# A selective-scan layer on one core: each engine's work on a chunk reordered as a pipeline over two chunks, and the gated output transposed in fp32

## The diff under test

The gated output z gets an fp32 tile of its own. TensorE transposes it in fp32 (four transposes in place of eight in fp16) into a PSUM bank of its own; ScalarE takes the high half straight from PSUM and VectorE subtracts it there for the low half, where before the split came ahead of the transposes and VectorE copied the result. The weighted x has its own tile, and so has the square. The lists of ScalarE, VectorE, GpSimd and TensorE are reordered: x, dt*x, the weighted x, the scaled state, the carried y and the masked products of chunk k+1 are made during chunk k, and TensorE begins a chunk with three to four half units. Convolutions, weight splits and evacuations are placed one by one; per tile the convolutions stand at c = 0 (one), c = 1 (three) and c = 2 (two). In the diff, lines of the old lists that only went elsewhere are left out, as are most placements of side work.

```diff
+        wx = sb("wx", [P, GC])
...
-        z16 = sb("z16", [P, 2, GC], F16)
+        z = sb("z", [P, GC])
+        square = sb("square", [P, GC], F16)
...
-        ps = [ctx.enter_context(nc.psum_tensor(f"m_ps{i}", [P, 512], F32)) for i in range(7)]
-        p_proj, p_out, p_x, p_misc, p_y, p_v = ps[0:2], ps[2], ps[3], ps[4], ps[5], ps[6]
+        ps = [ctx.enter_context(nc.psum_tensor(f"m_ps{i}", [P, 512], F32)) for i in range(8)]
+        p_proj, p_out, p_x, p_misc, p_y, p_v, p_zT = ps[0:2], ps[2], ps[3], ps[4], ps[5], ps[6], ps[7]
...
-        p_zT = p_x[:].bitcast(F16).rearrange("p (h i t) -> p h i t", h=2, i=XT)
...
+            def x_out(k):
+
+                act.wait_ge(xtr_done, k + 1)
+                at_least(act, ydx_done, k)
+                nc.scalar.activation(xs[:], p_x[:], ACT.Copy).then_inc(xs_ready, 1)
...
+            def wx_out(k):
+
+                act.wait_ge(wx_done, k + 1)
+                at_least(act, snew_done, k)
+                nc.scalar.activation(wx16[:, 0, :], wx[:], ACT.Copy).then_inc(wx_high, 1)
...
+            def squares(k, c):
+
+                act.wait_ge(y_done, k + 1)
+                nc.scalar.activation(square[:], y[:], ACT.Square, accum_out=sumsq[:, c % 2:c % 2 + 1]).then_inc(sq_done, 1)
+
+            def z_out(k):
+
+                act.wait_ge(ztr_done, k + 1)
+                at_least(act, out_done, 2 * k)
+                nc.scalar.activation(zT16[:, 0], p_zT[:].rearrange("p (i t) -> p i t", i=XT), ACT.Copy).then_inc(z_high, 1)
...
+                        b_out(k)
...
                         decay_exps(k)
+                        if not first:
+                            z_out(k - 1)
...
+                        g_out(k)
...
+                        if more:
+                            x_out(k + 1)
...
+                        if more:
+                            decay_rows(k + 1)
...
+                        if s == 1 and c == NC - 1:
+                            if more:
                                 act.wait_ge(state_full, 16 * (j + 2))
                                 state_high(k + 1, state_in[:])
+                        else:
+                            state_high(k + 1, state[:])
+                        if more:
+                            dx_out(k + 1)
+                            wx_out(k + 1)
...
+                        squares(k, c)
+                        ns, nc_ = (s, c + 1) if c < NC - 1 else (1 - s, 0)
+                        if more:
+                            if c == NC - 1:
+                                act.wait_ge(rec_full[1 - s], 16 * (j + 1) if s == 0 else 16 * (j + 2))
+                            decay_gaps(k + 1, ns, nc_, 0, 5)
...
+                        if more:
+                            decay_gaps(k + 1, ns, nc_, 5, 6)
...
+                        if more:
+                            decay_gaps(k + 1, ns, nc_, 6, HG)
...
 
             steps(act, body)
+            z_out(STEPS * 8 - 1)
...
-                        pool.wait_ge(dx_split, k + 1)
-                        nc.gpsimd.tensor_tensor(heads(dtx[:]), heads(dtx[:]), per_head(record(s, A_W, c)),
+                        pool.wait_ge(dtx_done, k + 1)
+                        at_least(pool, wx_split, k)
+                        nc.gpsimd.tensor_tensor(heads(wx[:]), heads(dtx[:]), per_head(record(s, A_W, c)),
                                                 ALU.mult).then_inc(wx_done, 1)
+                        if not first:
+                            power(k - 1, c - 1)
...
-            def zt_out(k):
-
-                dve.wait_ge(ztr_done, k + 1)
-                at_least(dve, out_done, 2 * k)
-                nc.vector.tensor_copy(zT16[:], p_zT).then_inc(zt_evac, 1)
+            def z_low(k):
+
+                dve.wait_ge(z_high, k + 1)
+                nc.vector.tensor_tensor(zT16[:, 1], p_zT[:].rearrange("p (i t) -> p i t", i=XT), zT16[:, 0],
+                                        ALU.subtract).then_inc(z_split, 1)
+
...
+            def scaled_state(k, j, s, c):
+
+                fresh = s == 0 and c == 0
+                if fresh:
+                    at_least(dve, state_stored, 16 * j)
+                at_least(dve, st_done, k)
+                nc.vector.tensor_tensor(heads(state[:]), heads(state_in[:] if fresh else state[:]),
+                                        per_head(record(s, A_ETOT, c)), ALU.mult).then_inc(st_scaled, 1)
...
+                        if c == 0 and ahead:
+                            if s == 1:
                                 group_constants(j + 1)
+                            convolve(nj, ns, 0)
                         dve.wait_ge(skip_done, k + 1)
                         dve.wait_ge(t_done, k + 1)
                         nc.vector.tensor_tensor(y[:], y[:], xs[:], ALU.add).then_inc(ydx_done, 1)
...
+                        if c == 1 and ahead:
+                            convolve(nj, ns, 1)
                         dve.wait_ge(g_high, k + 1)
                         nc.vector.tensor_tensor(g16[:, 1], dec[:], g16[:, 0], ALU.subtract).then_inc(g_split, 1)
                         dve.wait_ge(snew_done, k + 1)
                         dve.wait_ge(st_scaled, k + 1)
                         nc.vector.tensor_tensor(state[:], state[:], p_v[:], ALU.add).then_inc(st_done, 1)
+                        if more:
+                            if c == NC - 1:
+                                dve.wait_ge(rec_full[ks], 16 * (kj + 1))
+                            times_dt(k + 1, ks, kc)
                         if not first:
+                            if c == 1:
+
+                                dve.wait_ge(acc_full[s], 16 * (j // G + 1))
+                            add_out(k - 1, 0, ps_, pc)
                         dve.wait_ge(intra_done, k + 1)
                         dve.wait_ge(ydx_done, k + 1)
                         nc.vector.tensor_tensor(y[:], y[:], p_y[:], ALU.add).then_inc(y_done, 1)
...
+                        if more:
+                            state_low(k + 1, state_in[:] if (s == 1 and c == NC - 1) else state[:])
                         if c == 0:
                             dve.wait_ge(sg_ready, NC * v + 2)
                         elif c == 2:
                             dve.wait_ge(sg_ready, NC * v + NC)
+                        at_least(dve, ztr_done, k)
                         dve.wait_ge(y_done, k + 1)
+                        nc.vector.scalar_tensor_tensor(z[:], y[:], SCALE, sg[:, c, :], op0=ALU.mult,
                                                        op1=ALU.mult).then_inc(z_done, 1)
...
+                        if c == 2 and ahead:
+                            convolve(nj, ns, 4)
...
+                        if c == 1 and ahead:
+                            convolve(nj, ns, 2)
...
+                        if more:
+                            dx_low(k + 1)
+                            scaled_state(k + 1, kj, ks, kc)
...
+                        if more:
+                            wx_low(k + 1)
+                        if not first:
+                            add_out(k - 1, 1, ps_, pc)
+                        if c == 2 and ahead:
+                            convolve(nj, ns, 5)
...
                         dve.wait_ge(sq_done, k + 1)
                         at_least(dve, rstd_done, k - 1)
                         nc.vector.tensor_scalar(var[:, c % 2:c % 2 + 1], sumsq[:, c % 2:c % 2 + 1], OUT_POW2 / GC,
                                                 EPS * OUT_POW2, ALU.mult, ALU.add).then_inc(var_done, 1)
+                        if more:
+                            mask_cb(k + 1)
+                            carried_y(k + 1, ks, kc)
+                            decayed_cb(k + 1)
...
+                        z_low(k)
...
+                        if c == 1 and ahead:
+                            convolve(nj, ns, 3)
 
             steps(dve, body)
...
             def gated_transposes(k):
 
-                pe.wait_ge(z_split, k + 1)
+                pe.wait_ge(z_done, k + 1)
+                at_least(pe, z_split, k)
+                for i in range(XT):
+                    last = nc.tensor.transpose(p_zT[:, i * P:(i + 1) * P], z[:, i * P:(i + 1) * P], ident32[:])
+                last.then_inc(ztr_done, 1)
+
+            def x_transposes(k, v, s, c):
+
+                if c == 0:
+                    pe.wait_ge(silu_done, NCT * v + XT)
+                at_least(pe, xs_ready, k)
+                for i in range(XT):
+                    last = nc.tensor.transpose(p_x[:, i * P:(i + 1) * P], xT[:, s, i, c * P:(c + 1) * P], ident32[:])
+                last.then_inc(xtr_done, 1)
+
+            def carried(k, v, s, c):
+
+                t = slice(c * P, (c + 1) * P)
+                if c == 0:
+                    pe.wait_ge(bc_split, 2 * (v + 1))
+                pe.wait_ge(st_split, k + 1)
+                at_least(pe, st_done, k)
+                three(p_v[:], lambda x: bc[:, s, 1, x, t], lambda x: st16[:, x, :], True, True).then_inc(inter_done, 1)
+
+            def chunk_products(k, s, c):
+
```

(175 more changed lines are left out.)

178 lines of the change are left out of this document (77 added, 101 removed).

## The computation

```python
# L = 2048 tokens, 8 groups of 8 heads of 64 channels, state of 128 per channel
proj = xn @ in_proj_w.T                    # gate | x, B, C | dt
conv = conv_bias + sum over 4 taps of pad[:, k:k+L] * conv_weight[:, k]
x, B, C = split(silu(conv))
dt = softplus(dt + dt_bias); dA = exp(-exp(A_log) * dt)
state = state * dA + (dt * x) outer B      # over the tokens, for each head
y = state . C + x * D
y = y * rsqrt(mean of y*y over the group + eps) * norm_weight
out = (y * silu(gate)) @ out_proj_w.T
```

## The kernel as it stood

| | |
|---|---|
| time, median of 3 runs | 3446.45 us (3444.03 to 3447.37) |
| the profiled execution | 3444.43 us, span 3442.6 us |
| TensorE busy | 3101.8 us (90%) |
| VectorE busy | 2523.4 us (73%) |
| ScalarE busy | 2046.7 us (59%) |
| GpSimd busy | 340.6 us (10%) |
| granted TensorE clock, mean | 0.966 of full speed |

### One profiled run, no edit

The page is one execution under the profiler, slowest core; times in us unless marked ns, Lnnn a source line. Parts: engine busy times, 40 slices in busy tenths (PEclk is TensorE's granted clock), DMA queues, the critical chain, the costliest instruction groups (busy, mean ns, idle before and its releaser), DMA issues.

```text
span 3442.6 us, 53821 instructions
## 1 busy us (share of the span) xinstructions
PE 3101.8 (90%) x18180; PEld 1509.6 (44%) x18180; DVE 2523.4 (73%) x4266; ACT 2046.7 (59%) x3579; POOL 340.6 (10%) x406
## 2 busy tenths in 40 slices
PE   7997889999989899899999899998989999998996
PEld 3553444444444444444444344444444444444442
DVE  5664677777777777777778677777777777777775
ACT  2113566666666666666666566666666666666664
POOL 0000011010101011110101001111010101101011
PEclk9998999999999999999999999999999999999998
DMA  4413112212121212212123321212121222212111
GB/s 155 156 60 147 50 66 72 72 62 71 48 68 52 76 59 73 66 61 78 48 92 122 116 72 67 72 48 78 42 81 54 67 72 68 71 48 80 54 36 71
DMA packets 74831, 253.89 MB, mean 74 GB/s; under 512 B 8576, under 2 KB 13952, under 8 KB 73856
## 3 DMA queue, kind: packets, MB, share of 16 engines
q1 hardware_dynamic: 56064, 182.56, 15.7%
q10 hardware_dynamic: 18432, 67.12, 5.8%
HBM read 219.04 MB, written 30.61 MB: 73 GB/s over the span
## 4 chain that ended last, share of the span: by engine, by line
PE 35%; DVE 26%; issue 18%; ACT 10%; DVEq 1%; DMA 1%; ACTq 0%; SPq 0%
PE m_ps L1058 34%; DVE m_conv L924 6%; DVE W_hl L889 6%; ACT m_dec L763 3%; DVE m_y L1027 2%; DVE m_conv L920 2%; ACT W_hl L708 2%; DVE m_dtx L979 2%; DVE m_wx L997 2%; ACT m_z L847 1%; ACT m_dec L769 1%; ACT m_z L845 1%; DVE m_xs L1033 1%; DVE m_st L936 1%; DVE m_acc L950 1%
## 5 line engine op out<-in xcount | busy, mean ns | idle before, releaser
L1058 PE MATMUL m_ps<-xn_hl,W_hl 128*128 128x512 f16 x4608 | 1081.5, 388 | 16.3 <-PEq L77 16.2
L1058 PE MATMUL m_ps<-W_hl,m_zT 128*128 128x512 f16 x3072 | 720.4, 383 | 76.6 <-DVE m_zT L942 41.4
L1058 PE MATMUL m_ps<-W_hl,xn_hl 128*128 128x512 f16 x3072 | 712.8, 386 | 0.0
L1058 PEld LDWEIGHTS m_ps<-xn_hl,W_hl 128*128 128x128 f16 x4608 | 448.0, 100 | 532.3 <-issue 68.8
L1058 PEld LDWEIGHTS m_ps<-W_hl,m_zT 128*128 128x128 f16 x3072 | 293.2, 98 | 470.8 <-issue 77.7
L1058 PEld LDWEIGHTS m_ps<-W_hl,xn_hl 128*128 128x128 f16 x3072 | 298.8, 100 | 349.4 <-issue 28.2
L924 DVE SCALAR_TENSOR_TENSOR m_conv<-m_raw,m_cwg,m_conv 128x512 f32<-128x512 f32 x576 | 433.0, 752 | 22.1
L950 DVE SCALAR_TENSOR_TENSOR m_acc<-m_ps,m_norms,m_acc 128x512 f32<-128x512 f32 x256 | 191.2, 747 | 230.6 <-PE m_ps L1058 230.6
L763 ACT ACTIVATE m_dec<-m_dec,m_rec 128x128 f32<-128x128 f32 x1024 | 323.5, 386 | 7.1 <-DMA m_dec<-la_scratch 6.7
L845 ACT ACTIVATE m_z<-m_y 128x512 f16<-128x512 f32 x128 | 80.7, 630 | 339.2 <-DVE m_y L1027 339.2
L889 DVE SCALAR_TENSOR_TENSOR W_hl<-stage_w,W_hl 128x1024 f16<-128x1024 f32 x157 | 187.7, 1221 | 82.0 <-ACT W_hl L708 82.0
(11 more groups left out here) (130 smaller groups left out, 3921.2 us busy)
## 6 DMA issues: line engine op xcount, KB each, us to landing
stage_w<-in_w_proj SPq DMA_DIRECT2D x160, 512.0 KB, 3.6
m_dec<-la_scratch ACTq DMA_DIRECT2D x128, 512.0 KB, 3.7
stage_w<-in_w_out SPq DMA_DIRECT2D x64, 512.0 KB, 5.6
p_xrow<-in_x SPq DMA_DIRECT2D x16, 512.0 KB, 4.7
part_scratch<-p_orow SPq DMA_DIRECT2D x16, 512.0 KB, 2.9
m_acc<-part_scratch SPq DMA_DIRECT2D x4, 2048.0 KB, 8.7
out<-m_acc SPq DMA_DIRECT2D x4, 2048.0 KB, 6.7
stage_w<-in_w_base SPq DMA_DIRECT2D x8, 512.0 KB, 4.0
```

The costliest lines, as they stand in the source:

```text
L1058: last = nc.tensor.matmul(out, lhs(a), rhs(b), start=first and n == 0, stop=stop and n == 2)
```

## Measured

Faster: a run takes 9.2% less time than it did.

The changed kernel takes 3127.28 us (3123.41 to 3131.68, 4 runs) against 3445.86 us; the ratio is 0.9076, 95% interval 0.906 to 0.9092.

The account below looks back on a forecast made before the run. TensorE was taken to bound the kernel, busy 21.9 of 24.0 us per chunk. Of 241 us in three waits, about 1.4 us in each of 128 chunks comes back: 3446 - 180 = 3266 us, range 3190 to 3375.

Parts of the forecast that it names:

- TensorE's waits at their own length: TensorE's main loop: only idle time, about 2.1 us per chunk, can be won; 180 us taken back, no change in busy time.
- the 32.1 us of waits for the split weights: TensorE's waits for the split weights: not addressed by the reordering, so 32.1 us may stay.
- the waits for the weighted x, the evacuated B and the transposed output: TensorE's largest round-trip waits inside one chunk, 124.1, 74.9 and 41.4 us: what the reordering addresses, 241 us in all.
- VectorE's uneven load: Chunk c = 1, three convolutions, 21.7 us against TensorE's 21.9: late g split or state stalls TensorE; 180 of 241 us won.
- The transposes cost TensorE the same: Transposes of the gated output on TensorE: 512 at fp32 counted like 1024 at fp16, bringing nothing.
- The subtraction from PSUM at its old price: VectorE's subtraction for the low half of z: reads PSUM in place of SBUF, counted at its old price.
- In-order lists may stop TensorE by 2.5 us in each chunk: VectorE and ScalarE queues holding two chunks' work: a wait at their head only moves the waits, about 3500 us; slower 0.10.

## Looking back

### Why the prediction missed

The prediction said faster, 3266 us with a range of 3190 to 3375; the kernel took 3127.28 us. The direction and the mechanism held. The step that failed is the size of the gain: the prediction took back TensorE's waits at their own length and let its busy time stay as it was, and that busy time fell by 99.2 us; and it left the 32.1 us of waits for the split weights standing, which went.

**Main cause: the order over two chunks takes TensorE's waits away.** TensorE bounded the kernel and still waited 278 us in its main loop, mostly for round trips through other engines inside one chunk. With the results of chunk k+1 made during chunk k, these waits are 66 us. Three runs show that the order does it. The new order with the old fp16 path of z, eight transposes and VectorE's copy (and with the split of z placed early in VectorE's list), took 3104 us, as fast as the changed kernel or faster. The new path and tiles in the old order took 3419 us, 0.8% under the kernel before. So the fp32 transposes are not what made the kernel faster. And putting back late one part of the lead alone (the carried y and the B and C.B products issued two half units into their own chunk) took 3389 us, 262 us more than the changed kernel, with the same work. The order also places the convolutions and weight splits one by one; no run separates that from the lead.

**TensorE bounds it, and the waits for the weighted x, the evacuated B and the transposed output are what there is to win: right.** Those three were 240 us of the 278 (124.1 + 74.9 + 41.4 = 240.4; the prediction wrote 241). Their rows after are none, none and 8.7 us.

**VectorE's uneven load would leave 60 us of the three waits: the mechanism was wrong, and the size came out by luck.** The prediction took c = 1, the chunk with three convolutions and 21.7 us of VectorE's work against TensorE's 21.9, to be one in which a late g split stops TensorE by some microseconds each time. VectorE's work in these chunks is 21.6 us, as said, but TensorE never waits for the g split there. It does so 13 times, 20.0 us together, and each time in the first chunk of a step: in 12 of the 13, VectorE stood still for 5.9 to 8.0 us before the convolution that stands ahead of the split. What makes it stand still there is not shown. Of the three waits 8.7 us are left in place of 60, but other waits grew by 52 us, so that without the split weights the waits fell by 179.7 us where the sum had 180.

**The split weights' 32.1 us may stay: wrong.** The change places the splits one by one, and that wait has no row left. With it and some gaps too short to be listed, TensorE's idle time fell by 216.8 us in place of 180.

**A wait was counted at its own length: this is the term that was left out.** TensorE's busy time fell by 99.2 us, and the sum had zero there. In the kernel before, twelve matmuls that usually take 2.75 us took 4.44 us after a wait of 3.76 us, with the granted clock at 0.50, 1.2 GHz in place of 2.4, for part of them. Such slow blocks took 76 us in all before and 11 us after, which is 65 of the 99 us. With stalls of some 6 us put into the changed kernel once in four chunks, the time grew by 279 us for 203 us of waiting, the rest in the same matmuls. Another part is the pipeline's drain, the end of a matmul that the next one would have covered: from 400 us on TensorE waited 169 times before and 37 times after, and a matmul that stands alone takes 379 ns where one in a stream adds 216 (2.59 us from one block of twelve to the next). 132 x 0.163 us = 22 us is an estimate from these rows. The Trainium skill has the same pair of figures for a 512-column matmul ("TensorE: Matmul & The Clock Gate", Single matmul latency and Phases on the wall clock), and the trace agrees. The transposes give 3.6 us. Some 9 us of the 99 are not accounted for.

**The transposes cost TensorE the same: right** (76.8 us after, 80.4 before). **The subtraction from PSUM at its old price: right** (685 ns, 692 before).

**In-order lists may stop TensorE by 2.5 us in each chunk, 3500 us: did not happen here, but it is near.** With the split of z ahead of the transposes, and its low half behind the out-projection's second addition in VectorE's list, TensorE waited 151.2 us for it and the kernel took 3284 us. Two steps earlier in the list the wait was 3.9 us and the time 3104 us: 180 us by the place of one instruction of 0.68 us.

What stays open: why the old path with its split early is 23 us faster than the changed kernel. TensorE's wait for the g split is 1.6 us there in place of 20.0, and VectorE's standstills at the head of a step are 11.4 us in 3 in place of 84.6 in 13; that is most of the difference, but why they are fewer no run separates.

### What to carry to other kernels

When the engine that bounds a kernel waits for round trips through others, the gain is in how much of its own work stands between a result's issue and its use, not in shortening the chain: here the new order with the old path of z took 10% off, and the new path in the old order 0.8%. Count a wait of the bounding matmul engine at its length plus what the matmuls behind it lose; here the slow blocks alone were 28% of the waits (76 us beside 269, from 400 us on). And judge a data path only with its instructions in the right place of the in-order lists: one instruction behind a waiting one made a good path look 157 us worse.

### What the runs showed of the hardware

In the kernel before and in the run with a stall in every chunk, waits of 1 to 2 us were followed by matmuls at full speed or nearly (0.01 to 0.2 us lost on average), waits of 2 to 3 us by 1.0 to 1.2 us lost, and waits of 3 to 4 us by about 1.6; the stalls of 5 us and more, in both runs that have them, lost 1.9 to 2.4 us. These are averages: single waits of 1 to 2 us in the kernel before lost up to 2.5 us. A product of two broadcast rows on GpSimd took 1038 ns where one was made in each chunk, and 1226 ns on average (1037 to 1899) where four were made in a row, each waiting for the one before; why, no run shows. Four in a row stopped TensorE for 5 to 7.6 us.
